# Splitting and interleaving VectorE's parts in the first stage of a graph network kernel

**Profile.** The page is one execution under the profiler, slowest core; times in us unless marked ns, Lnnn a source line. Parts: engine busy times, 40 slices in busy tenths (PEclk is TensorE's granted clock), DMA queues, the critical chain, the costliest instruction groups (busy, mean ns, idle before and its releaser), DMA issues. The chain is left out here.

```text
span 2464.0 us, 52479 instructions
## 1 busy us (share of the span) xinstructions
PE 2195.7 (89%) x12620; PEld 1549.5 (63%) x12620; DVE 2033.2 (83%) x6014; ACT 1393.1 (57%) x3163; POOL 1802.7 (73%) x1974
## 2 busy tenths in 40 slices
PE   0899999999999999999995499999969999999993
PEld 0566666666666666666663389999846666666662
DVE  1799999999989999988974688888638888888883
ACT  0666666666666666656652277777624444444442
POOL 2788878888888788887871177777736878888884
PEclk9999999999999999989987799999979999999996
DMA  5566666666666666655662377777645656666661
GB/s 172 164 202 186 196 186 186 184 198 186 195 186 187 186 196 184 197 168 181 190 158 66 88 226 241 246 248 251 211 132 165 180 176 181 186 184 192 190 196 36
DMA packets 277221, 448.54 MB, mean 182 GB/s; under 512 B 92514, under 2 KB 108456, under 8 KB 276946
## 3 DMA queue, kind: packets, MB, share of 16 engines
q1 hardware_dynamic: 199474, 309.42, 41.7%
q0 software_dynamic: 48896, 73.00, 11.9%
q10 hardware_dynamic: 28800, 65.55, 7.0%
HBM read 290.60 MB, written 171.76 MB: 188 GB/s over the span
## 5 line engine op out<-in xcount | busy, mean ns | idle before, releaser
L554 POOL DMA_INDIRECT xg<-in_x,sidx x208 | 219.6, 1056 | 113.5 <-issue 60.8
L1168 POOL DMA_INDIRECT x<-x1d,tidx x200 | 242.5, 1212 | 72.5 <-issue 72.5
L554 POOL DMA_INDIRECT xg<-in_x,didx x208 | 232.3, 1117 | 70.2 <-issue 70.2
L1511 POOL DMA_INDIRECT out_rows<-od,tidx x200 | 223.8, 1119 | 57.1 <-issue 56.8
L1498 POOL DMA_INDIRECT xg<-x,sidx x200 | 208.4, 1042 | 64.9 <-issue 60.1
L620 PE MATMUL banks<-rad,w_sb 64*96 64x512 f32 (+1 forms) x500 | 169.5, 638 | 56.4 <-DVE p_s L836 36.2
L766 ACT ACTIVATE x1n<-xn,shift,r 128x160 f32<-128x160 f32 x400 | 175.2, 512 | 38.9 <-ACT outn L798 32.7
L798 ACT ACTIVATE outn<-un,shift,r 128x160 f32<-128x160 f32 x400 | 174.7, 513 | 7.6 <-POOL shift L594 7.6
L1640 ACT ACTIVATE agg<-banks 128x192 f32<-128x192 f32 x200 | 66.0, 330 | 199.7 <-PE banks L1590 199.7
L697 PE MATMUL banks<-w_sb,Ts 128*128 128x96 f32 x800 | 158.3, 280 | 3.6 <-ACT Tv L781 1.4
L687 PEld LDWEIGHTS banks<-id_sb,x1n 128*128 128x128 f32 (+1 forms) x800 | 92.6, 135 | 105.6 <-issue 105.5
(11 more groups left out here) (237 smaller groups left out, 7015.1 us busy)
## 6 DMA issues: line engine op xcount, KB each, us to landing
ybc<-edge_rows SPq DMA_DIRECT2D x250, 192.0 KB
xn<-in_x SPq DMA_DIRECT2D x100, 320.0 KB, 4.6
x<-x1n ACTq DMA_DIRECT2D x100, 320.0 KB, 4.8
out_rows<-outn ACTq DMA_DIRECT2D x100, 320.0 KB, 2.4
ybc<-edge_rows SPq DMA_DIRECT2D x100, 256.0 KB
dline<-dst_line SPq DMA_DIRECT2D x100, 256.0 KB
self_rows<-selfo SPq DMA_DIRECT2D x50, 384.0 KB
selfo<-self_rows SPq DMA_DIRECT2D x50, 384.0 KB, 5.5
```

Of the source, the lines that this page charges most:

```text
L554: pool.indirect_dma_start(out=xg[u][:, side * TG + t, :], out_offset=None, in_=x, in_offset=bass.IndirectOffsetOnAxis(ap=idx[:, t:t + 1], ...
L1168: pool.indirect_dma_start(out=x1, in_=x1d[u][:, t, :], in_offset=None, out_offset=bass.IndirectOffsetOnAxis(ap=tidx[u][:, t:t + 1], axis=0 ...
L1511: pool.indirect_dma_start(out=out, in_=od[u][:, t, :], in_offset=None, out_offset=bass.IndirectOffsetOnAxis(ap=tidx[u][:, t:t + 1], axis=0 ...
```

**Timings so far.**

| What | Value |
|---|---|
| median of 3 runs | 2462.7 us (2457.66 to 2468.79) |
| profiled execution, its own time | 2465.8 us |
| its span | 2464.0 us |
| busy in the span: TensorE, VectorE, ScalarE, GpSimd | 2195.7, 2033.2, 1393.1, 1802.7 us |
| busy in the 1100 us from 100 to 1200: TensorE, VectorE, ScalarE, GpSimd | 1049.69, 1015.77, 728.22, 895.25 us |
| granted TensorE clock in those 1100 us | 0.99 |

**Task.**

```python
s_n, v_n = _equiv_layernorm(s, v, gamma_s, beta_s, gamma_v)
msg_s = (s_n @ Ws_src)[src] + (s_n @ Ws_dst)[dst]
msg_v = jnp.einsum('ncx,cd->ndx', v_n, Wv_src)[src] + jnp.einsum('ncx,cd->ndx', v_n, Wv_dst)[dst]
y0, y1 = (rsh[:, 0], rsh[:, 1:4])
w1 = rbf @ W_rbf
m1_s, m1_v = _cg_tp(msg_s, msg_v, y0, y1, w1[:, :CS], w1[:, CS:2 * CS], ...)
a = (m1_s @ W_alpha).reshape(e, H, AS_)
...
val_s = m1_s @ Ws_val
val_v = jnp.einsum('ecx,cd->edx', m1_v, Wv_val)
val_v = val_v * jax.nn.sigmoid(val_s @ Wg)[..., None]
m2_s, m2_v = _cg_tp(jax.nn.sigmoid(val_s), val_v, y0, y1, w2_ss, w2_sv, w2_vs, w2_vv0, w2_vv1)
hs = (m2_s @ Ws_vlin).reshape(e, H, AS_)
hv = jnp.einsum('ecx,cd->edx', m2_v, Wv_vlin).reshape(e, H, AV, 3)
...
x = _layernorm(x + _L0_gnn_ref(x, ...), axis=-1)
# nodes, as far as they need no edge: norm, self product, gates, sum, norm
out_s = s @ Wsc_s / np.sqrt(MUL0); scalars = silu(out_s[:, :64]); gates = silu(out_s[:, 64:])
x = _layernorm(x + node_features + feats, axis=-1)
```

**Modification.** VectorE's parts are split at places inside the functions and put into its list in another order: the aggregates (`node_mean`, `node_mean_out`) no longer follow their statistics directly, the second node group's output aggregate moves to the next period, between the two halves of the outer sum, the product `p_s` stands between the two halves of the node sum, and the radial features stand ahead of the centring. On GpSimd the edge norm's root comes before the first node group's root. No instruction is added or removed but one wait of VectorE on its own reduction.

```diff
--- before.py
+++ after.py
@@ -598,8 +598,8 @@
                         node(ATTEND, root_u, 1)
                         node(MESSAGE, root_x1, 1)
                         at(MESSAGE, gather_src)
+                        at(NORM, root)
                         node(NORM, root_x1, 0)
-                        at(NORM, root)
                         node(MESSAGE, root_u, 0)
                         at(MESSAGE, gather_dst)
 
@@ -839,6 +839,8 @@
 
                         dve.wait_ge(x_in[u], 128 * i + 128)
                         v.tensor_reduce(sums[u][:], xg[u][:, :, 0:CS], mybir.AxisListType.X, ALU.add).then_inc(s0["sums_ok"], 1)
+
+                    def centre(i, u):
                         wait_old(dve, s0["zT_vd"], i, u)
                         dve.wait_ge(s0["sums_ok"], new(i, u))
                         for side in range(2):
@@ -848,6 +850,7 @@
                                                           xg[u][:, n, 0:CS], ALU.mult, ALU.add)
                         last.then_inc(s0["xc_ok"], 1)
 
+                    def radial_features(i, u):
                         dve.wait_ge(rbf_in[u], 64 * i + 64)
                         wait_old(dve, s0["w_prev"], i, u)
                         v.tensor_tensor(rad[u][:], rbf_rep[u][:], y_rep[u][:], ALU.mult).then_inc(s0["r_ready"], 1)
@@ -857,7 +860,6 @@
                         wait_old(dve, s0["z_ready"], i, u)
                         v.tensor_reduce(ssq[u][:, 0, :], sq_s[:].rearrange("p t s c -> p (t s) c"), mybir.AxisListType.X, ALU.add)
                         v.tensor_reduce(ssq[u][:, 1, :], sq_v[:], mybir.AxisListType.X, ALU.add).then_inc(s0["ssq_ok"], 1)
-                        dve.wait_ge(s0["ssq_ok"], new(i, u))
 
                     def norm_end(i, u):
                         dve.wait_ge(s0["rstd_ok"], new(i, u))
@@ -871,8 +873,10 @@
                                         rstd[u][:, 1, :].rearrange("p (s t) -> p s t", s=2).unsqueeze(3).broadcast_to([P, 2, TG, CV3]),
                                         ALU.mult).then_inc(s0["z_ready"], 1)
 
-                    def products(i, u):
+                    def product_s(i, u):
                         product(i, u, msgs, "msgs_sb", 128, 2, "w_s", p_s, "p_s", "svy_ps")
+
+                    def product_dot(i, u):
                         product(i, u, msgv, "msgv_sb", 96, 0, "w_vv0", p_vv0, "p_vv0", "av_ps")
 
                     def product_next(i, u):
@@ -898,9 +902,13 @@
                         dve.wait_ge(s0["svy_sb"], new(i, u))
                         dve.wait_ge(s0["valv_ps"], new(i, u))
                         v.tensor_tensor(valv[u][:], valv[u][:], E(u, 0)[0:96, :], ALU.add).then_inc(s0["valv_sum"], 1)
+
+                    def gated_product(i, u):
                         dve.wait_ge(s0["valv_sum"], new(i, u))
                         dve.wait_ge(s0["gate_sb"], new(i, u))
                         v.scalar_tensor_tensor(valv[u][:], gate[u][0:96, :], 1.0, valv[u][:], ALU.add, ALU.mult).then_inc(s0["valv_sb"], 1)
+
+                    def spread(i, u):
                         dve.wait_ge(s0["valv_sb"], new(i, u))
                         for m, n in ((m_vs, 0), (m_dot, 1), (m_next, 2), (m_prev, 3)):
                             last = v.tensor_tensor(m[u][0:96, :], valv[u][:], ybc[u][0:96, n, :], ALU.mult)
@@ -912,6 +920,9 @@
                         v.tensor_tensor(uy[u][:], o[:, :, OUT0:192].unsqueeze(2).broadcast_to([P, TG, 3, CV]),
                                         y_all[:, bass.ds((2 * i + u) * (3 * TG), 3 * TG)].rearrange("p (t c) -> p t c", c=3)
                                         .unsqueeze(3).broadcast_to([P, TG, 3, CV]), ALU.mult).then_inc(s0["uy_sb"], 1)
+
+                    def sum_outer(i, u):
+                        o = out_tiles(u)
                         dve.wait_ge(s0["uy_sb"], new(i, u))
                         dve.wait_ge(h_out[u], 16 * i + 16)
                         v.tensor_tensor(h_sb[u][:, :, CS:D], o[:, :, 0:96], uy[u][:].rearrange("p t c k -> p t (c k)"), ALU.add
@@ -923,6 +934,9 @@
                         for t in range(TG):
                             last = v.bn_stats(st1[u][:, t, :], xn[u][:, t, :])
                         last.then_inc(sn["x1_bn"], 1)
+
+                    def node_mean(i, n):
+                        u, turns = n % 2, 2 * i + n // 2
                         dve.wait_ge(sn["x1_bn"], new_node(i, n))
                         wait_old_node(dve, sn["x1_shift"], i, n)
                         dve.sem_inc(go, 1)
@@ -941,14 +955,23 @@
                             last = v.tensor_tensor(
                                 feats[u][:, 2 * m:2 * m + 2, 96:MSG].rearrange("p t (k c) -> p t k c", c=3), g, o, ALU.mult)
                         last.then_inc(sn["gv_ready"], 1)
+
+                    def node_add(i, n):
+                        u, turns = n % 2, 2 * i + n // 2
                         wait_old_node(dve, sn["out_b"], i, n)
                         dve.wait_ge(sn["gv_ready"], new_node(i, n))
                         v.scalar_tensor_tensor(un[u][:], x1n[u][:], 2.0, feats[u][:, :, CV:MSG], ALU.mult, ALU.add
                                                ).then_inc(sn["u_ready"], 1)
+
+                    def node_stats(i, n):
+                        u, turns = n % 2, 2 * i + n // 2
                         dve.wait_ge(sn["u_ready"], new_node(i, n))
                         for t in range(TG):
                             last = v.bn_stats(st2[u][:, t, :], un[u][:, t, :])
                         last.then_inc(sn["u_bn"], 1)
+
+                    def node_mean_out(i, n):
+                        u, turns = n % 2, 2 * i + n // 2
                         dve.wait_ge(sn["u_bn"], new_node(i, n))
                         wait_old_node(dve, sn["u_shift"], i, n)
                         dve.sem_inc(go, 1)
@@ -959,18 +982,32 @@
                     def period(i, u):
                         at, node = in_turn(i, u), node_in_turn(i, u)
                         at(CLOSE, add_outer)
+                        node(ATTEND, node_mean_out, 1)
+                        at(CLOSE, sum_outer)
                         at(NORM, norm_start)
+                        at(NORM, radial_features)
+                        at(NORM, centre)
                         at(ATTEND, attended)
                         node(NORM, node_norm, 0)
                         at(NORM, norm_squares)
+                        node(NORM, node_mean, 0)
                         node(MESSAGE, node_sum, 0)
-                        at(MESSAGE, products)
+                        at(MESSAGE, product_s)
+                        node(MESSAGE, node_add, 0)
+                        at(MESSAGE, product_dot)
                         at(ATTEND, gated)
+                        node(MESSAGE, node_stats, 0)
+                        at(ATTEND, gated_product)
+                        node(MESSAGE, node_mean_out, 0)
+                        at(ATTEND, spread)
                         at(MESSAGE, product_next)
                         at(NORM, norm_end)
                         at(MESSAGE, products_left)
                         node(MESSAGE, node_sum, 1)
                         node(NORM, node_norm, 1)
+                        node(MESSAGE, node_add, 1)
+                        node(NORM, node_mean, 1)
+                        node(MESSAGE, node_stats, 1)
 
                     dve.wait_ge(primed, 1)
                     v.memset(sq_s[:, :, :, CS:], EPS)

```

**Estimate beforehand.** VectorE was taken to pace the first stage, its 38 us of pauses capped at 23 us by GpSimd's queue; about half was expected to arrive, 0.2 us a period or 10 us, giving 2452 us, range 2430 to 2474 us.

**Effect.** Slower: a run takes 1.2% more time than it did.

The changed kernel takes 2500.01 us (median of 4 runs, 2496.9 to 2501.53) against 2465.74 us for the kernel before (4 runs, 2457.66 to 2485.43): ratio of the recorded runs 1.0115, 95% interval 1.0061 to 1.0168 (the two medians alone give 1.0139, 34 us). The profiled spans are 2499.6 and 2464.0 us, 35.6 us apart; the last sums of the first stage starts at 1306.6 against 1260.9 us, so the stage lost 45.7 us in these two executions and 10 us came back behind it.

The account below looks back on a forecast made before the run.

Parts of the forecast that it names:

- VectorE's own pauses between statistics and mean: First stage, VectorE: each bn_aggr waits some 0.2 us behind its bn_stats; 0.76 us a period would go, times 50 38 us.
- TensorE's 0.7 us wait for p_s: First stage, TensorE: its 0.7 us a period waiting for product p_s would go, as p_s moves ahead of sum and statistics.
- p_s would now come before its weight is there: First stage: p_s arrives before TensorE has made its weight; a reason to expect only half the gain, no separate size.
- the cap: First stage, GpSimd: queue unchanged in content, no faster than about 24.1 us a period, so gain at most 50 x 0.46 = 23 us.
- The rival named in the forecast: First stage: later mean closes loop of gather, landing, sums with VectorE; sums waits 0.5 us a period, 2475 us; slower 0.16.

**Why the prediction was wrong.**

The forecast was 2452 us, a small gain, with 2430 to 2474 us as range; the kernel took 2500.01 us against 2465.74 (ratio 1.0115).

**The main cause.** GpSimd's list sets the pace of the first stage, and the new order of VectorE's instructions made that list longer though it holds the same work. The content of GpSimd's list, its instructions and the gaps between them without the waits for other engines, rose from 24.20 to 25.09 us a period. That is 0.89 us, times 50 it is 44 us, and the period grew by 0.82 us. Two measurements carry this. With the edge norm's root on GpSimd made a multiplication, 2.7 us lighter, the changed order took 2439.7 us: the loss was gone (and with it the late rows and falls of the clock told below). And in four variants of the changed kernel GpSimd hardly waits for another engine (under 0.2 us a period); their periods are their contents within 0.2 us (25.17 and 24.97, 25.21 and 25.14, 25.30 and 25.24, 25.65 and 25.54 us), and all are above the 24.86 us of the kernel before.

**What made the list longer.** VectorE's instructions with two operands in SBUF stretch the GpSimd instructions beside them, and in the new order more of them fall on gathers: 34 of 156 gathers by destination took 1.5 us or more before, 52 of 148 after. Two extra VectorE products with both operands in SBUF, against the same two with one operand in PSUM, cost 19.5 us (2498.4 against 2478.9 us). Longer instructions are about half of the 0.89 us: GpSimd's became longer by 0.44 us a period, the gathers by destination by 0.58 us and the others together shorter. The other half is idle time ahead of gathers, for which the profile names no cause; no run isolates it.

**What came on top: late rows and the clock.** The content does not give the whole loss, since the list would run at 25.09 us without any wait, 0.23 us or 12 us in all over the old period. The kernel before waited on GpSimd as well (0.48 us a period), because VectorE set the pace; the changed kernel waits 0.52 us, most of it behind two things.

First, the rows land late in 15 of 40 periods: where the last gather ended at 635.22 us its rows were there at 636.86, 1.64 us later; where it ended at 610.14 us, with the message store and the edge row loads issued at 609.38 and 610.12 us, they came at 613.45, 3.31 us later. In all profiled kernels together, from 160 to 1190 us, VectorE waited for 310 landings. The 43 where the edge row loads were issued before the last gather had ended took 2.92 to 5.57 us, and the other 267 took 1.52 to 1.98 us; the kernel before has no late one.

Second, TensorE's granted clock was 0.97 from 100 to 1200 us against 0.99 before: in or right behind pauses of TensorE of 1.7 to 3.6 us it fell to 1.2 GHz 13 times, for 58 us in all, against one fall of 17.1 us before. The falls are not the loss itself: four periods in a row without one, from 562.8 to 664.0 us, take 25.3 us each on average.

Two variants show what late rows, waits and clock are worth together. With the second group's node sum put back ahead of the next group's statistics the kernel took 2478.7 us, and with the second group's mean put back behind its own statistics 2484.8 us; neither has late rows from 160 to 1190 us, the clock falls twice in each, and the content hardly moved (24.97 and 25.24 us). The first gained 21 us, 6 of them by 0.12 us less content, the second 15 us in spite of 0.15 us more. So I estimate that of the 34 us some 15 to 23 came with late rows, waits and clock, and the other 11 to 19 are the longer list by itself; no run separates the late rows from the clock.

**Right:** VectorE's own pauses between statistics and mean, 0.76 us a period, and TensorE's 0.7 us wait for p_s did vanish. That p_s would now come before its weight is there was right too: VectorE waits 10.9 us in 600 us of span for it, and stands idle there for 10.3 us more without a named cause. None of these set the end.

**The step that failed** is the cap: the forecast took VectorE to set the pace and GpSimd's queue as "unchanged in content", so that GpSimd could turn in 24.1 us a period and up to 23 us could be gained. The instructions are the same, but their durations and the gaps between them are not, and the content rose to 25.09 us: a gather takes about 0.95 us alone and 1.66 to 1.87 us beside the larger VectorE instructions with two SBUF operands. The profile before had shown it, in two gathers of one period:

```profile
600.43 1.56 POOL L554 DMA_INDIRECT xg<-in_x,didx  x1 [0.27 <-issue]
602.30 0.95 POOL L554 DMA_INDIRECT xg<-in_x,didx  x1 [0.30 <-issue]
```

GpSimd had only 0.46 us a period to spare. An engine with 2% of slack whose instruction lengths depend on another engine's order should have been read as the bound.

The Trainium skill, SBUF — State Buffer, section "SBUF: two separate sides", says that VectorE and GpSimd share a pair of SBUF ports, held for a whole instruction, and that a VectorE instruction with two SBUF inputs contends with a GpSimd one that reads SBUF, whichever starts first winning. The two extra products agree (1.27 us against 0.95 us for the gather beside them). Where the gather starts first the traces differ: one that started 0.17 us ahead of the node sum took 0.95 us in all 19 cases before the change from 150 to 1100 us, where a product with a PSUM operand stood ahead of the sum, and one that started 0.23 us ahead took 1.86 us in all 12 cases after, where bn_stats stood there. The reason stays open.

**The rival named in the forecast** (the second group's mean, late, closes a loop over gathers and sums, 2475 us) had the right symptom and the wrong cause. VectorE does wait for the gathered rows, 2.66 us a period, but GpSimd had not been waiting for that mean: in the trace it was ready 1.5 us ahead of its root. The mean that GpSimd waited for was the first group's, 0.39 us a period, now behind the gated product; with that group's block back in one piece the kernel took 2490.2 us, and with the second mean back at the tail 2484.8 us. Neither restored the content (24.89 and 25.24 us). The loop is real but bounds lower: with the lighter root it closed at 24.45 us a period, just 0.1 us under the 24.55 us of the old order with the same root.

**The order of the roots on GpSimd** was not priced in the forecast. It helped: with the old order of the roots put back under the rest of the change the kernel took 2521.4 us.

What stays open: no single part of VectorE's new order holds the loss. The parts of VectorE's order put back one at a time gave 10 to 21 us each, by moving long instructions, late rows and waits about, and they were not tried together.

**What to carry to other kernels.**

Before reordering a busy engine, look for the engine with the least rest, waits and gaps counted, and see whether its instruction lengths vary for one shape: where they do, its work depends on its neighbour's order and a sum of unchanged work is no bound. Look too at what is issued near the last transfer that somebody waits for: a few tenths of a us decided here whether the rows landed in under 2 us or in about 3 us and more. On VectorE and GpSimd together, count the VectorE instructions with two SBUF operands and see which GpSimd instructions they fall on; with one operand in PSUM the gather beside them kept its 0.95 us here. A pause removed on an engine that others hold back comes back as a wait, and shifts all that follows.

**What the runs showed of the hardware.**

- An indirect gather of 128 rows that takes 0.95 us on GpSimd takes 1.27 us beside products of 128x384 with two SBUF operands and 1.66 to 1.87 us beside the larger node sum or scaling of z; beside the same products with one PSUM operand it takes 0.95 us.
- More work did not make the kernel slower: with two extra VectorE products (0.99 us a period) with a PSUM operand the changed kernel went from 2500.0 to 2478.9 us, each measured beside its own runs of the kernel before (ratios 1.0115 and 1.007, with overlapping intervals), with GpSimd's waits going from 0.52 us a period to none.
- Four gathers landed 1.52 to 1.98 us behind the end of the last one (267 cases), and 2.92 to 5.57 us behind it where SyncE's loads of the edge rows were issued before that end (43 cases).
- TensorE's clock fell to 1.2 GHz for 3.4 or 6.8 us, 13 times in 1100 us, each time within a pause of TensorE of 1.7 to 3.6 us or at most 1.6 us behind its end.
- GpSimd's power on 128x4 took 1.04 us at the least and up to 1.69 us beside VectorE's work; on 128x16 it took 2.89 to 3.63 us.
